# A layer norm, gated scan and ternary feed-forward kernel on one core: head and first tile in another order

## The chip, the cores and the metric

The kernel runs on one core of a Trainium2 chip. Its engines are PE (matmul), DVE (vector), ACT (scalar functions), POOL (GpSimd) and SP, which issues most DMAs; each works through its own instruction list in order and waits on semaphores. The metric is device time in microseconds, the median of several runs. Before the change it is 221.49 us (three runs, 221.26 to 221.65).

## The reference

The input is X with four batches of 1024 rows of 256. For each row, `xn = layernorm(X)`, and `z = layernorm(xn) * gamma + beta`. Then

```
A  = sigmoid(z Wa' + ba)          # gate
P  = cumprod(A)                   # along the 1024 rows
h  = P * (h0 + cumsum((z Wb' + bb) / (P + 1e-8)))
mix = (z Wc' + bc) * h + xn
ffn = gelu(xn T(W1)' + b1) T(W2)' + b2     # exact gelu, 1024 hidden
out = X + mix + ffn
```

where `T(W)` rounds `W / mean|W|` to -1, 0 or 1.

## The kernel before, in words

A tile is one batch (1024 rows, L; eight blocks of 128 rows). Every matmul product is kept exact to more than f16 by splitting an operand into a high and a low f16 part (`z_hi`, `z_lo`, `x_hi`, `x_lo`, `w_hi`, `w_lo`, `g_hi`, `g_lo`). There is no planner: the order on each engine is written out by hand, and PSUM is four slots of 128x1024 f32 (`slot[0]` to `slot[3]`) that are handed round.

**PE, per tile** (lines 646 to 678): eight up blocks (`up`, L603: 8 matmuls each, into `slot[f % 2]`, in tile 0 into all four slots in turn), six projections (`project`, L536: 12 matmuls each; two for the gate, two "in", two "read"), the transposes of the mixed state (`turn_mixed`, L613: 16), and 64 + 64 down matmuls with `g_hi` and `g_lo` (`down`, L618). The projections for the gate of tile t+1 run near the end of tile t. In tile 0 all four "in" and "read" projections (lines 574 to 580) stand ahead of the first up block, and `project_gates(1)` between the two down passes. DVE's `finish` (L838) adds the down sums to the residual rows, and SP stores them.

**The head of tile 0.** DVE takes statistics (`bn_stats`, L691) and moments, POOL the `-0.5` powers (L310, by halves of the tile), DVE the norm `zn` (L715), PE transposes it (L522), ACT makes `z_hi` (L412), DVE `z_lo` (L750). Weights are transposed on PE (L515), scaled to `w_hi` by ACT (L407), and DVE makes `w_lo` (L743). DVE then makes `xn` for tile 0 (`first_norm`, L715) ahead of `w_lo` of Wb and Wc. POOL makes `x_hi_rows` (L343) and the ternary weights (`ternary`, L350 to L356); `x_hi`, `x_lo`, `w1T` and `w2T` come by DMA transposes from SP's queue.

**The gated scan.** ACT makes the gate (L434); DVE scans it to `keep` (`decay`, L803), ACT turns that into a weight by a logarithm (L441) and a sigmoid (L445); DVE multiplies (`term`, L813), scans (`advance`, L823) and multiplies by the read projection (`read`, L830); ACT's `mixed` (L469) scales.

**Feed-forward.** ACT applies Gelu (L481) to each up block and copies it to `g_hi` (L465); POOL subtracts for `g_lo` (L364). There are four gelu buffers.

**For the next tile** DVE makes `xn` (L715), POOL `zn` (L323), ACT `z_hi_rows` and `x_hi_rows` (L451, L458), DVE `z_lo_rows` and `x_lo_rows` (L758), and SP's queue transposes all four by DMA. In tile 0 this stands on POOL between its fourth and fifth `g_lo`, and on ACT behind the last gelu.

## Time and profile before

| | us |
|---|---|
| median of three runs | 221.49 |
| the profiled execution, its whole time | 223.4 |
| its span, from first to last instruction | 221.6 |
| PE busy | 197.4 (89%) |
| DVE, ACT, POOL busy | 138.7, 137.9, 139.7 |

One execution was traced. Times in the trace count from the span's start. "Busy" is time with an instruction running; an idle gap is put down to the engine whose semaphore ended it. Matmul records of a row overlap a little, so starts, not ends, are compared below.

### The profile page before, as it was taken

What the parts mean: (1) busy time and instruction counts of PE and PEld (TensorE: products, weight loads), DVE (VectorE), ACT (ScalarE), POOL (GpSimd) and SP (SyncE); (2) the same over time, 40 slices, a digit from 0 to 9 for tenths busy, and PEclk for the clock granted to TensorE, in tenths of its full rate; (3) what the DMA queues carried; (4) which work ended last, traced back from release to release, by engine and by line L of the source; (5) the groups of instructions that cost most, each with busy time, mean ns of one, the idle gap of its engine ahead of it and who ended that gap; (6) DMA issues with size and microseconds to landing.
All of it is one profiled execution on the core that took longest, in us unless ns stands there. A gap on an engine that the chain in (4) does not pass through costs nothing.

```text
span 221.6 us, 3068 instructions
## 1 busy us (share of the span) xinstructions
PE 197.4 (89%) x1190; PEld 119.6 (54%) x1190; DVE 138.7 (63%) x215; ACT 137.9 (62%) x129; POOL 139.7 (63%) x117
## 2 busy tenths in 40 slices
PE   5779099769792899999999999999999999999994
PEld 4545044323491367444449884444489844445983
DVE  3798999993369966986996249667143316262022
ACT  2168338449973069989399865693998345648200
POOL 1676603987999999659839980399296005671900
PEclk9969979999999599999999999999999999999999
DMA  6789946540009904650063037500540220000014
GB/s 193 236 295 227 274 82 115 169 95 0 3 1 197 182 4 142 142 95 3 1 128 61 3 121 163 95 3 0 97 92 3 95 95 3 0 0 0 3 47 142
DMA packets 44197, 19.99 MB, mean 90 GB/s; under 512 B 33796, under 2 KB 43928, under 8 KB 44184
## 3 DMA queue, kind: packets, MB, share of 16 engines
q1 hardware_dynamic: 43728, 19.40, 36.3%
q10 hardware_dynamic: 456, 0.40, 0.6%
q8 instruction: 9, 0.15, 0.3%
q14 instruction: 4, 0.03, 0.1%
HBM read 7.22 MB, written 4.19 MB: 52 GB/s over the span
## 4 chain that ended last, share of the span: by engine, by line
PE 68%; DVE 13%; POOL 6%; issue 5%; DMA 4%; ACT 2%; SPq 0%; DVEq 0%
PE slot L536 24%; PE slot L618 22%; PE slot L603 19%; DVE state L823 3%; DVE xn L715 3%; PE slot L613 2%; DMA rows<-in_L_attn_X_dram 2%; POOL rsqrts L310 2%; DMA z_hi<-z_hi_rows 2%; POOL zn L323 2%; POOL g_lo L364 2%; DVE keep L803 1%; DVE x_lo_rows L758 1%; DVE w_lo L743 1%; ACT z_hi_rows L451 1%
## 5 line engine op out<-in xcount | busy, mean ns | idle before, releaser
L364 POOL TENSOR_TENSOR g_lo<-gelu,g_hi 128x1024 f16<-128x1024 f32 x32 | 77.6, 2449 | 49.3 <-ACT g_hi L465 49.3
L481 ACT ACTIVATE gelu<-slot,par 128x1024 f32<-128x1024 f32 x32 | 35.5, 1111 | 35.1 <-PE slot L603 35.0
L603 PE MATMUL slot<-x_hi,w1T 128*128 128x512 f16 x128 | 38.1, 379 | 4.1 <-DVE state L830 3.1
L603 PE MATMUL slot<-x_lo,w1T 128*128 128x512 f16 x128 | 38.1, 379 | 0.0
L536 PE MATMUL slot<-z_hi,w_hi 128*128 128x512 f16 x96 | 27.2, 406 | 10.7 <-DVE w_lo L743 5.3
L465 ACT CAST g_hi<-gelu 128x1024 f16<-128x1024 f32 x32 | 32.5, 1042 | 0.0
L838 DVE TENSOR_TENSOR rows<-slot,rows 128x512 f32<-128x512 f32 x16 | 10.9, 689 | 32.1 <-PE slot L618 32.1
L618 PE MATMUL slot<-w2T,g_hi 128*128 128x256 f16 x256 | 29.3, 273 | 0.0
L618 PE MATMUL slot<-w2T,g_lo 128*128 128x256 f16 x256 | 28.6, 273 | 0.0
L536 PE MATMUL slot<-z_hi,w_lo 128*128 128x512 f16 x96 | 26.9, 402 | 0.0
L618 PEld LDWEIGHTS slot<-w2T,g_lo 128*128 128x128 f16 x256 | 25.0, 98 | 3.1
L618 PEld LDWEIGHTS slot<-w2T,g_hi 128*128 128x128 f16 x256 | 25.1, 98 | 2.8
L536 PE MATMUL slot<-z_lo,w_hi 128*128 128x512 f16 x96 | 26.0, 391 | 0.0
L715 DVE TENSOR_SCALAR xn<-rows,minus_mean,rsqrts 128x256 f32<-128x256 f32 x32 | 19.5, 677 | 7.0 <-POOL rsqrts L310 7.0
L603 PEld LDWEIGHTS slot<-x_hi,w1T 128*128 128x128 f16 x128 | 12.2, 98 | 19.4 <-DVE state L830 4.1
L536 PEld LDWEIGHTS slot<-z_hi,w_hi 128*128 128x128 f16 x96 | 9.6, 103 | 22.9 <-issue 8.1
L603 PEld LDWEIGHTS slot<-x_lo,w1T 128*128 128x128 f16 x128 | 12.5, 98 | 15.1
L803 DVE TENSOR_TENSOR_SCAN keep<-gate,slot 128x1024 f32<-128x1024 f32 x8 | 18.0, 2278 | 0.7 <-ACT gate L434 0.3
L333 POOL TENSOR_SCALAR rows<-rows,shift,growth 128x256 f32<-128x256 f32 x32 | 17.4, 559 | 0.0
L536 PEld LDWEIGHTS slot<-z_hi,w_lo 128*128 128x128 f16 x96 | 9.9, 103 | 12.9 <-issue 2.8
L813 DVE SCALAR_TENSOR_TENSOR slot<-slot,bias_scaled,keep 128x1024 f32<-128x1024 f32 x6 | 7.7, 1292 | 14.4 <-PE slot L536 14.3
L536 PEld LDWEIGHTS slot<-z_lo,w_hi 128*128 128x128 f16 x96 | 9.7, 101 | 12.4 <-issue 1.9
(83 smaller groups left out, 244.7 us busy)
## 6 DMA issues: line engine op xcount, KB each, us to landing
out_dram<-rows SPq DMA_DIRECT2D x16, 256.0 KB, 2.1
rows<-in_L_attn_X_dram SPq DMA_DIRECT2D x3, 1024.0 KB, 6.1
rows<-in_L_attn_X_dram SPq DMA_DIRECT2D x4, 256.0 KB, 4.2
g_hi<-in_L_ffn_W_dram SPq DMA_DIRECT2D x1, 1024.0 KB, 5.7
gate<-in_L_ffn_W_dram SPq DMA_DIRECT2D x1, 1024.0 KB, 4.8
gelu<-in_L_attn_Wa_dram ACTq DMA_DIRECT2D x1, 256.0 KB, 4.3
gelu<-in_L_attn_Wb_dram SPq DMA_DIRECT2D x1, 256.0 KB, 6.0
gelu<-in_L_attn_Wc_dram SPq DMA_DIRECT2D x1, 256.0 KB, 6.0
```

Source lines behind the costliest of these rows:

```text
L333: nc.gpsimd.tensor_scalar(r, r, shift[:, t, s:s + 1], growth[:, t, s:s + 1], ALU.add, ALU.mult).then_inc(residual_done, 1)
L364: nc.gpsimd.tensor_tensor(g_lo[:, f, :], gelu[:, f % G_BUFFERS, :], g_hi[:, f, :], ALU.subtract).then_inc(g_lo_done, 1)
L465: nc.scalar.copy(g_hi[:, f, :], gelu[:, f % G_BUFFERS, :]).then_inc(g_hi_done, 1)
L481: nc.scalar.activation(gelu[:, f % G_BUFFERS, :], up_slot(t, f)[:], ACT.Gelu, bias=par[:, B1 + f:B1 + f + 1], scale=1.0 / ROW_SCALE).then_ ...
L536: mm = nc.tensor.matmul(dst[:, c], w[:, k, j * P:(j + 1) * P], z[:, half_subs(half), k, :], start=(n == 0), stop=(n == len(passes) - 1))
L603: mm = nc.tensor.matmul(dst[:, c], w1T[:, f, k, :], xs[:, half_subs(half), k, :], start=(k == 0 and n == 0), stop=(k == KB - 1 and n == 1))
L618: return nc.tensor.matmul(pair_sums(s // 2)[:, s % 2 * D:(s % 2 + 1) * D], g[:, f, s * P:(s + 1) * P], w2T[:, f, :], start=False, stop=sto ...
L715: nc.vector.tensor_scalar(dst[:, s, :], tile_rows(t, s, 1), minus_mean[:, t, s:s + 1], rsqrts[:, t, which, s:s + 1], ALU.add, ALU.mult).th ...
L803: nc.vector.tensor_tensor_scan(keep[:, e, :], gate[t % 2][:, e, :], gate_slot(t, 0)[:, 0:1].broadcast_to([P, L]), 1.0, ALU.mult, ALU.add). ...
L813: nc.vector.scalar_tensor_tensor(dst, in_slot(t, e)[:], bias_scaled[:, KB + e:KB + e + 1], keep[:, e, :], ALU.add, ALU.mult).then_inc(term ...
L823: nc.vector.tensor_tensor_scan(state[:, e, :], gate[t % 2][:, e, :], src, state0_scaled[:, e:e + 1], ALU.mult, ALU.add).then_inc(state_don ...
L838: nc.vector.tensor_tensor(r, pair_sums(i), r, ALU.add).then_inc(out_done, 1)
```

## The change

**Loads.** Wa and beta go to SP's queue, Wb and Wc ahead of W1; W2 comes as two halves and the ternary work and the W1 transposes go by halves.
**First norms.** Of the first four `zn` blocks of tile 0, DVE makes two and ACT two, before the second half's moments. The weights' transposes come in two lots ahead of the gate matmuls. The gate matmuls run by halves of the tile, those with `z_hi` first.
**Tile 0's x.** POOL makes `xn`; PE transposes it, ACT and DVE make `x_hi` and `x_lo` from PSUM (no DMA transposes).
**Order on PE in tile 0.** One "in" and one "read" projection come ahead of the up blocks; the second "in" and "read" stand behind up blocks 5 and 6. All up blocks use `slot[0]` and `slot[1]`. In every tile `turn_mixed` moves from ahead of the down matmuls into the pass with `g_lo`, two transposes behind each block's eight matmuls.
**Scan of tile 0.** The sigmoid behind the logarithm becomes a Tanh on ACT (`balance`) between the first gelus, and `0.5 x + 0.5` on POOL (`keep_of`).
**Lows and norms.** There are five gelu buffers. DVE makes `g_lo` of tile 0's blocks 3 to 5; POOL makes tile 1's `xn` there, DVE tile 1's `zn` (with the powers copied to PSUM). The residual's shift is worked out on POOL with two operations in place of four on DVE. The last tile's last block has its own PSUM place, add and store.

Added lines and context, cut and moved eight columns to the left; the lines taken out stand in the kernel above.

```diff
+G_BUFFERS = 5
 PIECES = 4
+VECTOR_LOWS = (3, 6)
...
     for i in range(PIECES):
         sp.dma_start(tile_rows(0, i * n, n).rearrange("p (s d) -> p s d", d=D),
                      x_rows[:, 0, i * n:(i + 1) * n, :]).then_inc(piece_loaded[i], 16)
+    sp.dma_start(w_proj[:, 0:KB, :], Wa.rearrange("(k p) d -> p k d", p=P)).then_inc(proj_loaded[0], 16)
+    sp.wait_ge(piece_loaded[PIECES - 3], 16)
     for i, w in ((1, Wb), (2, Wc)):
         sp.dma_start(w_proj[:, i * KB:(i + 1) * KB, :],
                      w.rearrange("(k p) d -> p k d", p=P)).then_inc(proj_loaded[i], 16)
+    sp.dma_start(beta_rows[:], beta.rearrange("(a d) -> a d", a=1).broadcast_to([P, D])).then_inc(beta_loaded, 16)
+    sp.dma_start(w1_rows.rearrange("p (f d) -> p f d", d=D),
+                 W1.rearrange("(f p) d -> p f d", p=P)).then_inc(w1_loaded, 16)
+    for k in range(KB):
+        sp.dma_start(w2_rows[:, k * FF:(k + 1) * FF], W2[k * P:(k + 1) * P, :]).then_inc(w2_loaded[k], 16)
...
+    sp.wait_ge(w1_loaded, 16)
     load_x(1)
+    for h in range(2):
+        sp.wait_ge(w1_ternary, h + 1)
+        sp.dma_start_transpose(w1T[:, h * FB // 2:(h + 1) * FB // 2].rearrange("p f k q -> p (f k) q"),
+                               w1_tern[:, h * L:(h + 1) * L]).then_inc(w1_turned[h], 16)
     load_x(2)
     for k in range(KB):
+        sp.wait_ge(w2_ternary, k + 1)
         sp.dma_start_transpose(w2T[:, :, k * P:(k + 1) * P], w2_tern[:, k * FF:(k + 1) * FF]
                                ).then_inc(w2_turned, 16)
+    load_x(3)
...
+    def keep_of(e):
+        pool.wait_ge(balance_done, e + 1)
+        nc.gpsimd.tensor_scalar(keep[:, e, :], keep[:, e, :], 0.5, 0.5, ALU.mult, ALU.add).then_inc(keep_done, 1)
...
     norm_rsqrts(0, slice(0, HSUBS), 4)
     norm_rsqrts(0, slice(HSUBS, SUBS), 8)
     pool.wait_ge(zn_done, SUBS)
+    first_norm(0)
     ternary(0, w1_rows, w1_tern, w1_rounded, w1_ternary)
+    ternary(1, w2_rows, w2_tern, w2_rounded, w2_ternary, between=keep_of)
+    norm_rsqrts(1, slice(0, SUBS), 12)
+    keep_of(1)
+    for f in range(VECTOR_LOWS[0]):
+        low_gelu(0, f)
+    first_norm(1)
+    for f in range(VECTOR_LOWS[1], FB):
+        low_gelu(0, f)
+    residuals(0)
     for t in range(TILES):
+        if t >= 1:
+            for f in range(FB):
+                low_gelu(t, f)
...
+    act.wait_ge(first_shift_made, 1)
+    for s in range(HSUBS // 2, HSUBS):
+        nc.scalar.activation(zn[:, s, :], tile_rows(0, s, 1), ACT.Identity,
+                             bias=first_shift[:, s - HSUBS // 2:s - HSUBS // 2 + 1],
+                             scale=rsqrts[:, 0, 1, s:s + 1]).then_inc(zn_done, 1)
     act.wait_ge(gamma_ready, 1)
+    high_weights(turned_first, 0, KB, 1)
+    high_first(0, z_turned, slot[2], z_hi[0], z_hi_first)
+    high_weights(turned_rest, KB, NPROJ, 2)
+    high_first(1, z_turned, slot[3], z_hi[0], z_hi_first)
+    magnitude_sums(0, w1_rows, magnitudes, w1_loaded)
+    def first_gates():
+        act.wait_ge(bias_ready, 1)
+        for h in range(2):
+            for e in range(KB):
+                act.wait_ge(first_gate_summed, KB * h + e + 1)
+                mm = nc.scalar.activation(gate[0][:, e, h * HALF:(h + 1) * HALF], first_gate(h, e), ACT.Sigmoid,
+                                          bias=bias_gate[:, e:e + 1], scale=1.0 / PROJ_SCALE)
+                mm.then_inc(gate_done if h == 1 else first_gate_done, 1)
...
+        nc.scalar.activation(keep[:, e, :], keep[:, e, :], ACT.Tanh, scale=0.5).then_inc(balance_done, 1)
...
+    first_gates()
+    high_first(0, x_turned, x_turn_slot[0], x_hi, x_hi_first)
+    for k in range(KB):
+        half = slice(k * FF, (k + 1) * FF)
+        magnitude_sums(1 + k, w2_rows[:, half], magnitudes[:, half], w2_loaded[k])
+    high_first(1, x_turned, x_turn_slot[1], x_hi, x_hi_first)
+    for e in range(KB):
+        log(0, e)
     for t in range(TILES):
         for f in range(FB):
             act.wait_ge(up_summed, FB * t + f + 1)
             n = FB * t + f - G_BUFFERS + 1
             if n > 0:
+                wait_low(act, n)
+            nc.scalar.activation(gelu[:, f % G_BUFFERS, :], slot[f % 2][:], ACT.Gelu,
                                  bias=par[:, B1 + f:B1 + f + 1], scale=1.0 / ROW_SCALE).then_inc(gelu_done, 1)
+            if t == 0 and f < KB:
+                balance(f)
+            elif t == 0 and f < G_BUFFERS:
+                g_high(t, f - KB)
+                if f == G_BUFFERS - 1:
+                    g_high(t, f - 1)
+            elif f >= 1:
+                g_high(t, f - 1)
+            if t + 1 < TILES and f == (5 if t == 0 else 1):
+                high_z(t + 1)
+            if 1 <= t < TILES - 1 and f == 3:
                 high_x(t + 1)
+            if t >= 1 and f == 4:
                 mixed(t, 0)
         g_high(t, FB - 1)
         if t == 0:
             high_x(1)
+            mixed(0, 0)
+        mixed(t, 1)
         if t + 1 < TILES:
             gates(t + 1)
+            for e in range(KB):
+                log(t + 1, e)
             keeps(t + 1)
...
+    def project_gates_half(h, parts):
+        for e, low_z in ((e, low_z) for low_z in parts for e in range(KB)):
+            if low_z:
+                pe.wait_ge(z_lo_first, h + 1)
+                if h == 1 and e == 0:
+                    average_magnitude(0, 1, slot[3][:, 0:1])
+            for n, (w, z) in enumerate(((w_hi, z_lo[0]),) if low_z else ((w_hi, z_hi[0]), (w_lo, z_hi[0]))):
+                for k in range(KB):
+                    mm = nc.tensor.matmul(first_gate(h, e), w[:, k, e * P:(e + 1) * P], z[:, half_subs(h), k, :],
+                                          start=(not low_z and n == 0 and k == 0), stop=(low_z and k == KB - 1),
+                                          skip_group_check=True)
+            if low_z:
+                mm.then_inc(first_gate_summed, 1)
...
+    keep_warm(18)
     pe.wait_ge(par_loaded, 16 * 6)
     nc.tensor.transpose(slot[1][:, 0:NPAR], par_rows[:], ident[0:NPAR, 0:NPAR]).then_inc(par_turned, 1)
+    keep_warm(8)
+    turn_weights(turned_first, 0, 1)
+    keep_warm(6)
+    pe.wait_ge(zn_done, HSUBS)
+    turn_half(0, zn, slot[2], z_turned)
+    pe.wait_ge(gamma_ready, 1)
+    turn_weights(turned_rest, 1, 3)
+    keep_warm(1)
     pe.wait_ge(proj_lo, KB)
     pe.wait_ge(par_ready, 1)
     pe.wait_ge(z_hi_first, 1)
+    project_gates_half(0, (False,))
+    pe.wait_ge(zn_done, SUBS)
+    turn_half(1, zn, slot[3], z_turned)
+    project_gates_half(0, (True,))
+    pe.wait_ge(z_hi_first, 2)
+    project_gates_half(1, (False, True))
+    pe.wait_ge(xn_done, HSUBS)
+    pe.wait_ge(mean_floored, 1)
+    turn_half(0, xn, x_turn_slot[0], x_turned)
+    pe.wait_ge(xn_done, SUBS)
+    pe.wait_ge(first_gate_done, KB)
     pe.wait_ge(proj_lo, 2 * KB)
+    turn_half(1, xn, x_turn_slot[1], x_turned)
+    pe.wait_ge(gate_done, KB)
+    project(0, in_slot, KB).then_inc(in_summed, 1)
+    average_magnitude(1, 1 + KB, slot[0][:, HALF:HALF + 1])
+    pe.wait_ge(x_lo_first, 1)
+    project(0, read_slot, 2 * KB).then_inc(read_summed, 1)
...
+            if t >= 1 and f == 1:
+                project_in(t, 0)
+            elif t >= 1 and f == 3:
+                project_read(t, 0)
+            if f == 5:
+                project_in(t, 1)
+            if f == (6 if t == 0 else 5):
+                project_read(t, 1)
         if 1 <= t < TILES - 1:
             project_gates(t + 1)
         if t == 0:
             pe.wait_ge(w2_turned, 16 * KB)
         for h in range(2):
             pe.wait_ge(gelu_done, FB * t + FB - 1 + h)
+            if last_block(t, (h + 1) * HSUBS - 1):
+                pe.wait_ge(state_done, KB * TILES)
             for f in range(FB):
                 pe.wait_ge(g_hi_done, FB * t + f + 1)
                 for s in range(h * HSUBS, (h + 1) * HSUBS):
+                    down(t, s, f, g_hi)
         if t == 0:
             project_gates(1)
+        wait_low(pe, FB * t + FB)
         for s in range(SUBS):
             for f in range(FB):
+                down(t, s, f, g_lo)
+            if s == 0:
+                pe.wait_ge(mixed_done, KB * t + 2)
+            mm = turn_mixed(t, s)
+            if s % 2 == 1 or last_block(t, s + 1):
...
+    def second_norm():
+        dve.wait_ge(rsqrts_done, 3)
+        dve.wait_ge(read_done, 1)
+        nc.vector.tensor_copy(read_slot[:, 0:SUBS], rsqrts[:, 1, 1, :]).then_inc(rsqrts_placed, 1)
+        dve.wait_ge(rsqrts_placed, 1)
+        dve.wait_ge(moments_done, 12)
+        dve.wait_ge(z_turned, 2)
+        for s in range(SUBS):
+            nc.vector.scalar_tensor_tensor(zn[:, s, :], tile_rows(1, s, 1), minus_mean[:, 1, s:s + 1],
+                                           read_slot[:, s:s + 1].broadcast_to([P, D]),
+                                           ALU.add, ALU.mult).then_inc(zn_done, 1)
...
+    statistics(0, 0, HSUBS)
+    moments(0, 0, HSUBS, slice(0, HSUBS))
+    statistics(0, HSUBS, SUBS)
+    dve.wait_ge(rsqrts_done, 1)
+    dve.wait_ge(moments_done, 1)
+    nc.vector.tensor_tensor(first_shift[:], minus_mean[:, 0, HSUBS // 2:HSUBS], rsqrts[:, 0, 1, HSUBS // 2:HSUBS],
+                            ALU.mult).then_inc(first_shift_made, 1)
+    for s in range(HSUBS // 2):
+        norm(zn, 1, 0, s, zn_done)
+    moments(0, 1, SUBS, slice(HSUBS, SUBS))
     dve.wait_ge(par_turned, 1)
     nc.vector.tensor_copy(par[:], slot[1][:, 0:NPAR]).then_inc(par_ready, 1)
+    low_weights(turned_first, 0, KB, 0)
+    dve.wait_ge(beta_loaded, 16)
+    sum_beta(0, KB)
+    dve.wait_ge(rsqrts_done, 2)
+    dve.wait_ge(zn_done, HSUBS)
+    for s in range(HSUBS, SUBS):
+        norm(zn, 1, 0, s, zn_done)
     low_first(0, z_hi[0], z_lo[0], slot[2], z_hi_first, z_lo_first)
+    dve.wait_ge(par_ready, 1)
+    bias_of_gate()
+    nc.vector.tensor_scalar(par_scaled[:], par[:, PROJ_BIAS:STATE0 + KB], PROJ_SCALE, None,
+                            ALU.mult).then_inc(par_scaled_made, 1)
+    sum_beta(KB, 2 * KB)
     low_first(1, z_hi[0], z_lo[0], slot[3], z_hi_first, z_lo_first)
+    low_weights(turned_rest, KB, NPROJ, KB)
     scale(0, slot[3][:, 0:1])
+    sum_beta(2 * KB, NPROJ)
     place_zero(0)
     decay(0, 0)
+    low_first(0, x_hi, x_lo, x_turn_slot[0], x_hi_first, x_lo_first)
     decay(0, 1)
+    scale(1, slot[0][:, HALF:HALF + 1])
+    low_first(1, x_hi, x_lo, x_turn_slot[1], x_hi_first, x_lo_first)
+    biases_scaled()
     statistics(1)
     moments(1, 2, 2 * SUBS)
+    dve.wait_ge(bias_ready, 2)
     for t in range(TILES):
         if t >= 1:
             finish(t - 1, PAIRS - 1)
+        else:
+            term(0, 0)
+            advance(0, 0)
+            read(0, 0)
+        if t == 0:
+            second_norm()
+        elif t + 1 < TILES:
             first_norm(t + 1)
         if t >= 1:
             term(t, 0)
             advance(t, 0)
             read(t, 0)
+            if t + 1 < TILES:
+                low_z(t + 1)
+        term(t, 1)
+        advance(t, 1)
+        read(t, 1)
+        if t == 0:
+            low_z(1)
+            for f in range(*VECTOR_LOWS):
+                low_gelu(f)
+        if t + 2 < TILES:
+            statistics(t + 2)
         if t + 1 < TILES:
             low_x(t + 1)
+        if t >= 1 and t + 2 < TILES:
             moments(t + 2, t + 3, SUBS * (t + 3))
         if t + 1 < TILES:
             place_zero(t + 1)
             for e in range(KB):
                 decay(t + 1, e)
+        if t == 0:
+            moments(2, 3, SUBS * 3)
         for i in range(PAIRS - 1):
             finish(t, i)
```

## Rows read from the trace of the kernel before

**Rows 1.** The page, part 1: busy us (share) and instructions of each engine.
```profile
PE 197.4 (89%) x1190; PEld 119.6 (54%) x1190; DVE 138.7 (63%) x215; ACT 137.9 (62%) x129; POOL 139.7 (63%) x117
```

**Rows 2.** Windows: length, busy PE, PEld, DVE, ACT, POOL; PE clock, DMA share, GB/s.
```profile
14.68:27.35 12.67, 7.37 (x37) 3.90 (x37) 11.61 (x19) 9.04 (x10) 9.03 (x8) 0.90 1.06 274
...
39.12:58.80 19.68, 14.49 (x65) 5.92 (x64) 12.59 (x24) 14.29 (x15) 17.54 (x7) 1.00 0.27 73
...
72.58:87.39 14.81, 14.81 (x88) 9.26 (x89) 11.28 (x21) 7.84 (x7) 14.71 (x19) 0.82 0.43 97
87.39:132.46 45.07, 45.07 (x282) 27.63 (x280) 32.15 (x43) 37.55 (x34) 35.54 (x34) 1.00 0.32 71
```

**Rows 3.** Waits of PE: engine, line, who ended them; total us, times, longest.
```profile
PE slot L536 <- DVE w_lo L743: 5.3, 1, 5.3
PE slot L536 <- issue: 4.8, 1, 4.8
...
PE slot L613 <- ACT state L469: 1.6, 2, 1.1
```

**Rows 4.** The chain that ended last: start us, us, what.
```profile
19.72 6.26 DVE xn L715 x4
...
72.58 7.99 PE slot L536 x24
80.57 6.99 PE slot L618 x64
87.56 3.45 PE slot L603 x16
91.01 2.59 PE slot L536 x12
...
116.91 0.87 PE slot L613 x8
```

**Rows 5.** Timelines of DVE and POOL: start us, us, engine, line, operation.
```profile
6.49 1.66 POOL L310 TENSOR_TENSOR rsqrts<-with_eps,minus_half 128x8 f32<-128x8 f32 x1 [4.80 <-DVE with_eps L711]
...
9.21 1.38 DVE L715 TENSOR_SCALAR zn<-rows,minus_mean,rsqrts 128x256 f32<-128x256 f32 x4
...
19.82 2.05 POOL L350 TENSOR_SCALAR g_hi<-g_hi,per_scale 128x2048 f32<-128x2048 f32 x1 [1.95 <-DVE per_scale L791]
...
56.01 2.91 POOL L310 TENSOR_TENSOR rsqrts<-with_eps,minus_half 128x16 f32<-128x16 f32 x1
...
79.17 2.29 DVE L803 TENSOR_TENSOR_SCAN keep<-gate,slot 128x1024 f32<-128x1024 f32 x1
...
218.36 0.69 DVE L838 TENSOR_TENSOR rows<-slot,rows 128x512 f32<-128x512 f32 x1 [1.05 <-PE slot L618]
```

**Rows 6.** Groups by line: busy us, mean ns of one, idle before.
```profile
L481 ACT ACTIVATE gelu<-slot,par 128x1024 f32<-128x1024 f32 x32 | 35.5, 1111 | 35.1 <-PE slot L603 35.0
...
L481 ACT ACT_TABLE_LOAD x4 | 5.1, 1283 | 0.1
...
L465 ACT CAST g_hi<-gelu 128x1024 f16<-128x1024 f32 x32 | 32.5, 1042 | 0.0
...
L364 POOL TENSOR_TENSOR g_lo<-gelu,g_hi 128x1024 f16<-128x1024 f32 x32 | 77.6, 2449 | 49.3 <-ACT g_hi L465 49.3
...
L323 POOL TENSOR_SCALAR zn<-rows,minus_mean,rsqrts 128x256 f32<-128x256 f32 x24 | 13.2, 565 | 0.3
...
L823 DVE TENSOR_TENSOR_SCAN state<-gate,state_scaled,slot 128x1024 f32<-128x1024 f32 x6 | 14.1, 2347 | 0.2
...
L830 DVE SCALAR_TENSOR_TENSOR state<-slot,bias_scaled,state 128x1024 f32<-128x1024 f32 x8 | 10.3, 1284 | 5.9 <-PE slot L536 5.7
```

**Rows 7.** DMA issues: issuing queue, count, size, median us to landing.
```profile
gelu<-in_L_attn_Wb_dram SPq DMA_DIRECT2D x1, 256.0 KB, 6.0
...
w2T<-g_lo SPq DMA_TRANSPOSE x2, 3.2
...
z_lo<-z_lo_rows SPq DMA_TRANSPOSE x3, 4.2
```

More of the change, by code:

```diff
@@ L135, in build @@
         w1_loaded = sem("w1_loaded")
-        w2_loaded = sem("w2_loaded")
+        w2_loaded = [sem(f"w2_loaded{k}") for k in range(KB)]
         out_stored = sem("out_stored")
@@ L533, in project @@
                 for n, (w, z, k) in enumerate(passes):
-                    for half in halves:
+                    for half in range(2):
                         c = slice(half * HALF, (half + 1) * HALF)
@@ L596, in up @@
                 else:
                     pe.wait_ge(gelu_done, FB * t + f - 1)
-                dst = up_slot(t, f)
-                for k in range(KB):
-                    for n, xs in enumerate((x_hi, x_lo)):
-                        for half in range(2):
-                            c = slice(half * HALF, (half + 1) * HALF)
-                            mm = nc.tensor.matmul(dst[:, c], w1T[:, f, k, :], xs[:, half_subs(half), k, :],
-                                                  start=(k == 0 and n == 0), stop=(k == KB - 1 and n == 1))
@@ L605, in up @@
-                mm.then_inc(up_summed, 1)
-            def turn_mixed(i):
-                for b in range(2):
-                    s = 2 * i + b
-                    for e in range(KB):
-                        at = b * D + e * P
-                        nc.tensor.matmul(pair_sums(i)[:, at:at + P], state[:, e, s * P:(s + 1) * P], ident[:],
-                                         start=(b == 0 and e == 0), stop=False, is_transpose=True,
-                                         skip_group_check=True)
@@ L617, in down @@
-            def down(s, f, g, stop=False):
-                return nc.tensor.matmul(pair_sums(s // 2)[:, s % 2 * D:(s % 2 + 1) * D], g[:, f, s * P:(s + 1) * P],
-                                        w2T[:, f, :], start=False, stop=stop, skip_group_check=True)
+                if t == 0 and f == FB // 2:
+                    pe.wait_ge(w1_turned[1], 16)
+                dst = slot[f % 2]
+                passes = [(k, n) for k in range(KB) for n in range(2)]
+                if t == 0 and f == 0:
+                    passes = [(k, n) for n in range(2) for k in range(KB)]
@@ new lines, in up @@
+                for k, n in passes:
+                    if t == 0 and f == 0 and (k, n) == (0, 1):
+                        pe.wait_ge(x_lo_first, 2)
+                    for half in range(2):
+                        c = slice(half * HALF, (half + 1) * HALF)
+                        mm = nc.tensor.matmul(dst[:, c], w1T[:, f, k, :], (x_hi, x_lo)[n][:, half_subs(half), k, :],
+                                              start=(k == 0 and n == 0), stop=(k == KB - 1 and n == 1))
+                mm.then_inc(up_summed, 1)
@@ new lines, in turn_mixed, with down @@
+            def turn_mixed(t, s):
+                for e in range(KB):
+                    mm = nc.tensor.matmul(block_sums(t, s)[:, e * P:(e + 1) * P], state[:, e, s * P:(s + 1) * P], ident[:],
+                                          start=False, stop=(e == KB - 1), is_transpose=True, skip_group_check=True)
+                return mm
+            def down(t, s, f, g):
+                opens = g is g_hi and f == 0 and (s % 2 == 0 or last_block(t, s))
+                return nc.tensor.matmul(block_sums(t, s), g[:, f, s * P:(s + 1) * P], w2T[:, f, :], start=opens,
+                                        stop=False, skip_group_check=True)
```

427 lines of the change are left out of this document (163 added, 264 removed).

## The prediction, made before the change was run

> **What bounds the kernel now.** The page's first part comes first: PE is busy 89% of the span [rows 1]. That is an average, so the windows by stage come next. From 87.4 us a tile costs PE 45.07 us, busy in all of them at full clock [rows 2]; there nothing can be won but by fewer matmuls, which this change does not bring. Ahead of 87.4 it is otherwise. PE is idle for 5.3 us of the stretch from 14.68 and 5.2 of that from 39.12, and the stretch from 72.58 runs at a granted clock of 0.82. The waits name the causes [rows 3]: 5.3 us for DVE's `w_lo`, 4.8 us ("issue", with the transposes of `z_lo` still under way) ahead of tile 1's gate projections, 1.6 us for ACT's mixed state. The chain shows why `w_lo` is late: four `xn` norms on DVE, which take 6.26 us while POOL works on W1, stand ahead of it. It also prices the low clock: 24 projection matmuls take 7.99 us from 72.58, where twelve take 2.59 in a warm stretch, so 5.18 for 24 [rows 4]. So what bounds the kernel after 87.4 is PE's work, and before it the order in which DVE, ACT and POOL hand things to PE. I therefore lay out the first tile anew, up to the start of tile 1's up blocks (now 87.4), and carry the rest over.
>
> **Prices of PE work, warm** [rows 4]: an up block 1.73 us (16 matmuls in 3.45), a projection 2.59, a down pass 6.99, eight f32 transposes 0.87. Element-wise prices [rows 6]: Gelu 1.1, a copy to `g_hi` 1.04 (about 1.0 a step when they follow each other), a table load 1.28, POOL's `g_lo` 2.45 and norm 0.57, DVE's advance 2.35, a one-pass operation of 1024 elements 1.28.
>
> **Step 1, the first gate matmul (now 14.68).** POOL's first power ends at 6.49 + 1.66 = 8.15, but DVE starts the norms only at 9.21, behind the second half's moments, and the four take 1.38 to 10.6 [rows 5]. Now two (0.7) stand on DVE right behind the power and two on ACT beside them; with the small product that ACT needs (about 0.2) they end near 9.2: 1.4 earlier. Those two on ACT have no row: from 0.35 (DVE's) to 1.04 (a copy four times as wide); I take 0.45, and `w_hi`, queued behind them on ACT, still comes in time. The first gate matmuls no longer wait for `z_lo`, an operation of about 1.2 (by the 1.28 above). 14.68 - 1.4 - 1.2 = 12.1. PE's own list agrees: transposes of four blocks and of eight weight tiles, 0.87 each, behind a warm-up that ends near 9.8. The price is the second power, half a microsecond later; the second half of `zn` is not needed before 13.8. The weights' transposes wait on PE for Wb and Wc, and all gate matmuls stand behind them. The loads' issue moves from 7.3 to about 4.6, and they take 6.0 to land [rows 7]: 10.6 to 11.2, about when PE comes to them; 0 to 1 us may be lost here, I take 0. W1 now lands behind them, and its first reader is at 16.6. Further down SP's queue the loads of tiles 1, 2 and 3 stand before and between the W1 and W2 transposes; their statistics start at 28, 53 and in tile 1, so they cost nothing unless a ternary weight is 20 us late.
>
> **Step 2, up to the first "in" projection (now 27.35).** The four slow `xn` norms leave DVE for POOL, which makes eight in 8 x 0.57 = 4.5, to about 18; `w_lo` is done at about 18.5. From 12.1: eight half-gate matmuls 1.7 (+0.8, since in this place the clock was low before, 0.90 on the mean [rows 2]), a turn 0.9, four low ones 0.9 (16.4). ACT makes the second `z_hi` by 16.6, PE eight more by 18.4. Then it waits for ACT's sum of |W1|, 2.0 behind that `z_hi`, to 18.9; four low ones end at 19.8. Two turns of `xn` bring PE to 21.6, when ACT's four half sigmoids (0.6 each) are done too. So "in" starts at 21.7: 5.7 earlier.
>
> **Step 3, the first up block (now 39.12).** Two projections of 2.59 stand ahead of it instead of four, and the mean of |W2| (0.3): 27.2, 11.9 earlier. What it waits for: two scans with a low part between them, done at 26.3 on DVE; the halved W1, three POOL operations of about 1.0 (2.05 for the whole, [rows 5]) behind the scale at 19.4, and a transpose of 3.2 [rows 7], at 25.9. The scans read their second input from PSUM; such a scan took 2.29 beside a busy POOL [rows 5].
>
> **Step 4, tile 0's up blocks.** ACT is late next: `x_hi` ends at 25.2; a load, two logarithms and a load make it 29.9, and Gelu 0 ends at 31.0, while PE has two blocks ready at 30.7. From here ACT sets the pace at about two operations a block: PE's up 2 to 5 end at 32.8, 34.7, 36.7, 38.8; "in" 41.4, up 6 43.1, "read" 45.7, up 7 47.4. The other engines' due times: the first term needs the balanced weight (POOL, 33.2, between W2's operations); DVE's chain term, advance, read (1.3 + 2.35 + 1.3) ends at 38.2, its eight norms at 41.5, ahead of the "read" projection at 43.1. POOL's list (W2's six halves, two `keep_of` of about 1, the power 2.91 [rows 5], three `g_lo`) ends at 45.5; Gelu 7, at 47.5, needs the third. POOL's `xn` for tile 1 then ends at 50, the last `g_lo` at 55, and the pass that reads it starts at 59.8.
>
> **Step 5, to tile 1.** High downs 7.0 and 0.2 of waiting for `g_hi` (54.6), two gate projections 5.2 (59.8), low downs 7.0, sixteen transposes 1.75: 68.6 instead of 87.4, 18.8 less. The 4.8 us wait for `z_lo` should go: DVE's low part (2.3) follows its second read at 47.0, SP's transpose takes 4.2 [rows 7], so 53.6 to 54 against 54.6, which is close. Interleaved, the 16 transposes may show their weight loads: none to 0.14 each, 0 to 2.2 a tile. Groups of eight showed none, the nearest row: I take 0.
>
> **Step 6, the end.** The last tile's wait for the mixed state (1.6 - 1.1 = 0.5 [rows 3]) goes; the last add, 0.69 for 512 columns [rows 5], is halved (about 0.3): 0.8 less. The smaller store has no row, 0 to 0.5; I leave it out.
>
> **Sum.** 221.6 - 18.8 - 0.8 = 202.0 of span. To this I add 0.9 for what the layout leaves out: DVE's products with beta have two SBUF inputs and run beside POOL, and a DVE norm beside POOL took 6.26/4 = 1.57 us [rows 4] where it takes 0.35 alone [rows 5]; one such meeting in the head delays all behind it. 202.9. The profiled execution took 223.4 around a span of 221.6, and the median of the runs is 221.49, practically the span: 203.0 predicted.
>
> On that meeting the Trainium skill (SBUF - State Buffer, Who interferes with whom) says that the vector engine and GpSimd share one port pair as an exclusive lock, which a vector instruction takes if it has two SBUF inputs or runs in a two-port mode, and not with one SBUF input. The 1.57 against 0.35 agrees, and so does the 2.29 of the scan. By it DVE's three `g_lo` would each wait out one of POOL's; that stays within the time to 59.8, so it doesn't change the sum.
>
> **Rivals.**
> *Tanh needs a table of its own.* A Copy runs between Gelus without a load, but whenever Sigmoid, logarithm and Gelu follow each other the trace loads one (four loads ahead of Gelus, 1.28 each [rows 6]); Tanh has no row. If it loads, there are four loads more, around two Tanhs, just where ACT sets the pace: 4 x 1.28 = 5.1, 208. For it speaks that Tanh is a table function like those; against it only Copy's case, and the loads are 0 or 4. The forecast takes 0, so this stays as its bound above. 10%. The Trainium skill (ScalarE: Activation LUTs, Table sets: the hidden batching unit) names tanh with the sets of exp and sigmoid and gives Gelu a set of its own; by that list this rival holds. No row here shows it.
>
> *The head comes later than laid out.* Some twenty handovers are each put at their earliest. Three or four of them late by a microsecond (Wb and Wc, |W1|, the POOL lock) give +3.5: 206.5. 17%.
>
> *Tile 1's gate projections wait again.* If `z_lo` comes late, as now, up to 4.8 us of wait and 7.99 - 5.18 = 2.8 of low clock stay: +7.6, 210.5. It decides once DVE's low part ends later than about 50. For it: only some 0.8 of slack. Against it: nothing but one read stands ahead. 8%.
>
> *Slower: the clock stays low in tile 0.* With up blocks paced by ACT, PE idles a little at each. At 1.2 instead of 2.4 GHz every microsecond of PE work costs one more; tile 0 holds some 53 of them. The gain is lost if 19 run slow; if all do, 203 + 53 = 256, and with half, 229. Against it: from 39.12 to 58.80 PE idled 5.2 us in pieces, at a clock of 1.00; it fell only around waits of about 5 us [rows 2, 3]. 3%.
>
> *The change doesn't do what it says:* a wait that I overlook in tile 0 gives back all of it, about 221.5. 2%.
>
> **How the numbers follow.** The forecast (200.8 to 205) has 60%, the rivals 10, 17, 8, 3 and 2. The time is the forecast's, 203.0. The range 200.5 to 208.5 takes in the late head and the loads and leaves out the last three rivals, a short tail below and part of the late head. Below 200.5 the first tile would have to lose two of the 3.5 us of waits that the layout has. 0.2%, 0.4 us, is what a measurement can tell from no change: faster 0.95, same 0.02, slower 0.03.
>
> **What would show it.** Right: first gate matmul near 12, first "in" near 22, first up block near 27, Gelu 0 ending near 31, tile 1's up blocks from 69 and 45.07 a tile from there. Wrong: table loads around the Tanhs, an idle PE of over 2 us ahead of tile 1's gate projections, a granted clock well below 1 between 27 and 69, or tiles 1 and 2 longer than 45.1.

## The result, and the profile after

The changed kernel takes 203.11 us (median of four runs, 202.92 to 203.93) against 221.57 for the kernel before beside it: a ratio of 0.918, 95% interval 0.915 to 0.920. The forecast was 203.0, with a range of 200.5 to 208.5. Ratios, here and below, leave out a run that is over 1.5% above the fastest of its kernel, medians do not. The profiled execution took 202.92, with a span of 201.1.

Part 1 of its page, in the columns of [rows 1]:

```profile
PE 193.8 (96%) x1205; PEld 119.1 (59%) x1205; DVE 134.6 (67%) x195; ACT 139.4 (69%) x136; POOL 137.8 (69%) x129
```

PE is busy 96% instead of 89%, with 15 instructions more in 3.6 us less: what went is idle time and low clock. The windows show where, in the columns of [rows 2]; the stretches are bounded by the first gate matmul, the first "in" projection, the first up block, the high downs, and the first up blocks of tiles 1, 2 and 3:

```profile
11.37:20.05 8.68, 8.35 (x50) 5.09 (x51) 7.47 (x22) 6.90 (x10) 6.66 (x10) 1.00 0.74 261
20.05:25.59 5.54, 5.54 (x30) 2.72 (x28) 5.50 (x6) 5.51 (x8) 5.23 (x6) 1.00 0.25 47
25.59:45.60 20.01, 19.69 (x90) 8.27 (x89) 19.61 (x34) 19.18 (x19) 19.68 (x17) 1.00 0.62 157
45.60:66.70 21.10, 21.07 (x169) 16.52 (x168) 20.17 (x28) 15.69 (x14) 20.05 (x17) 1.00 0.55 99
66.70:112.91 46.21, 45.24 (x283) 27.52 (x281) 36.57 (x39) 36.10 (x33) 42.60 (x46) 1.00 0.34 78
112.91:157.98 45.07, 45.07 (x283) 27.57 (x280) 24.74 (x23) 33.36 (x30) 22.40 (x18) 1.00 0.32 71
```

The granted clock is 1.00 in all six, where 0.90 and 0.82 stood before [rows 2]. Tile 1's up blocks begin at 66.70 instead of 87.39, 20.7 earlier. Of these 20.7, 3.3 are won by the first gate matmul, 4.0 more by the first "in" projection, 6.2 more by the first up block and 7.2 behind it. Of the 6.2, 5.2 are two projections of 2.59 that now stand between the up blocks: this work was moved, not saved, and the stretch that took it in is still shorter, 41.1 instead of 48.3, since it fills time in which PE idled. Tile 2 takes the 45.07 us of before; tile 1 takes 46.21, which is new. PE's waits name the reason, in the columns of [rows 3]:

```profile
PE slot L644 <- DMA gamma_rows<-in_L_attn_gamma_dram: 2.1, 1, 2.1
PE slot L616 <- DMA z_lo<-z_lo_rows: 1.0, 1, 1.0
```

The 5.3 us for `w_lo`, the 4.8 ahead of tile 1's gate projections and the 1.6 for the mixed state are gone. The first wait left lies ahead of all work; the second lies in tile 1, ahead of tile 2's gate projections. Its cause stands in the timelines of DVE and POOL (start, us, operation):

```profile
79.07 1.28 DVE L940 SCALAR_TENSOR_TENSOR state<-slot,bias_scaled,state 128x1024 f32<-128x1024 f32 x1 [2.45 <-PE slot L616]
80.27 7.34 DVE L869 SCALAR_TENSOR_TENSOR z_lo_rows<-zn,z_hi_rows 128x2048 f16<-128x2048 f32 x1
```

```profile
77.06 8.41 POOL L410 TENSOR_TENSOR g_lo<-gelu,g_hi 128x1024 f16<-128x1024 f32 x4
85.83 3.77 POOL L410 TENSOR_TENSOR g_lo<-gelu,g_hi 128x1024 f16<-128x1024 f32 x1 [0.36 <-ACT g_hi L532]
```

`z_lo_rows`, 2.57 us long in tile 0, takes 7.34 here: it begins during the second of four `g_lo` on POOL that follow one another without a gap, and ends 2.1 us after the last of them. The four keep their 2.1 us each; the next one, beside the end of DVE's operation, takes 3.77. In the kernel before `z_lo_rows` stood behind DVE's norms, ahead of the term, and POOL's `g_lo` came later; now it stands behind the first read.

The sum of the two traces: 20.7 to tile 1, less 1.1 in tile 1, plus 1.0 at the end (from tile 3's first up block to the span's end 43.1 instead of 44.1) is 20.6, and the spans differ by 221.6 - 201.1 = 20.5, the same but for rounding. The medians differ by only 18.5; experiment 9 deals with the other 2.0.

### The profile page after: what moved, and what is told of

The parts are those of the page before. It is cut to its first block, busy times and chain, and to the rows that moved or that the text cites. A ratio compares the mean times of both kernels' runs of the same rounds, so it can differ in the third digit from the quotient of the medians.

```text
span 201.1 us, 3117 instructions
## 1 busy us (share of the span) xinstructions
PE 193.8 (96%) x1205; PEld 119.1 (59%) x1205; DVE 134.6 (67%) x195; ACT 139.4 (69%) x136; POOL 137.8 (69%) x129
## 4 chain that ended last, share of the span: by engine, by line
PE 74%; ACT 12%; DVE 5%; DMA 4%; issue 2%; POOL 1%; ACTq 0%; SPq 0%; DVEq 0%; POOLq 0%
PE slot L723 26%; PE slot L616 23%; PE slot L709 19%; DVE z_lo_rows L869 4%; PE slot L716 3%; ACT gelu L553 3%; DMA z_lo<-z_lo_rows 2%; ACT g_lo L464 2%; DMA rows<-in_L_attn_X_dram 1%; ACT g_hi L532 1%; ACT gate L483 1%; ACT keep L499 1%; PE slot L600 1%; ACT keep L511 1%; PE slot L630 1%
## 5 line engine op out<-in xcount | busy, mean ns | idle before, releaser
L410 POOL TENSOR_TENSOR g_lo<-gelu,g_hi 128x1024 f16<-128x1024 f32 x29 | 65.7, 2286 | 39.1 <-ACT g_hi L532 39.1
L723 PE MATMUL slot<-w2T,g_lo 128*128 128x256 f16 x256 | 33.2, 273 | 0.0
L616 PE MATMUL slot<-z_hi,w_hi 128*128 128x512 f16 x88 | 22.6, 379 | 1.0 <-DMA z_lo<-z_lo_rows 1.0
L616 PE MATMUL slot<-z_lo,w_hi 128*128 128x512 f16 x88 | 22.6, 379 | 0.0
L616 PE MATMUL slot<-z_hi,w_lo 128*128 128x512 f16 x88 | 22.6, 379 | 0.0
L933 DVE TENSOR_TENSOR_SCAN state<-gate,par_scaled,slot 128x1024 f32<-128x1024 f32 x8 | 18.8, 2347 | 0.3
L369 POOL TENSOR_SCALAR rows<-rows,growth,shift 128x256 f32<-128x256 f32 x32 | 17.4, 560 | 0.4
L344 POOL TENSOR_TENSOR rsqrts<-with_eps,minus_half 128x16 f32<-128x16 f32 (+1 forms) x5 | 12.0, 2405 | 7.8 <-DVE with_eps L816 7.8
L379 POOL TENSOR_SCALAR xn<-rows,minus_mean,rsqrts 128x256 f32<-128x256 f32 x16 | 14.3, 904 | 1.7 <-DVE zn L820 1.7
L940 DVE SCALAR_TENSOR_TENSOR state<-slot,bias_scaled,state 128x1024 f32<-128x1024 f32 x8 | 10.3, 1284 | 7.5 <-PE slot L616 7.3
```

The costliest lines, as they stand in the source:

```text
L344: nc.gpsimd.tensor_tensor(rsqrts[:, t, :, c], with_eps[:, t, :, c], minus_half[:, :, c], ALU.pow).then_inc(rsqrts_done, 1)
L369: nc.gpsimd.tensor_scalar(r, r, growth[:, t, s:s + 1], shift[:, t, s:s + 1], ALU.mult, ALU.add).then_inc(residual_done, 1)
L379: nc.gpsimd.tensor_scalar(xn[:, s, :], tile_rows(t, s, 1), minus_mean[:, t, s:s + 1], rsqrts[:, t, 0, s:s + 1], ALU.add, ALU.mult).then_in ...
L410: nc.gpsimd.tensor_tensor(g_lo[:, f, :], gelu[:, f % G_BUFFERS, :], g_hi[:, f, :], ALU.subtract).then_inc(g_lo_done, 1)
L616: mm = nc.tensor.matmul(dst[:, c], w[:, k, j * P:(j + 1) * P], z[:, half_subs(half), k, :], start=(n == 0), stop=(n == len(passes) - 1))
L723: return nc.tensor.matmul(block_sums(t, s), g[:, f, s * P:(s + 1) * P], w2T[:, f, :], start=opens, stop=False, skip_group_check=True)
```

## The experiments

My theory after the result: the gain is idle PE time and low clock ahead of tile 1, which had several causes one behind the other (DVE's norms beside POOL, the projections, `z_lo` late), so that each step taken back costs its own wait again; and the port that DVE and POOL share makes a small delay large. Rivals: one wait (`w_lo`) was most of it; or PE's work hides these parts. Not taken back, so shown by the landmarks alone, are the order of projections and up blocks, the gate matmuls by halves, the transposes of tile 0's x on PE and the interleaved `turn_mixed`. The last column of the table is the ratio's difference from the unaltered changed kernel's, times 222.2 us, since the time of the kernel before drifted from 222.2 to 222.9 between the three sets. The unaltered changed kernel itself had a ratio of 0.918 in the result and has 0.915 here, 0.7 us apart, so differences under 1 us rest on the traces too.

| kernel | median us | ratio to before (95%) | against the changed kernel |
|---|---|---|---|
| a_again (changed, unaltered) | 203.20 | 0.915 (0.911 to 0.918) | |
| a_z_early | 202.43 | 0.911 (0.908 to 0.914) | -0.8 |
| a_sigmoid | 208.93 | 0.940 (0.935 to 0.945) | +5.7 |
| a_xn_dve | 205.81 | 0.924 (0.921 to 0.927) | +2.0 |
| a_xn_dve_beside | 209.34 | 0.939 (0.937 to 0.942) | +5.5 |
| a_lows_pool | 210.21 | 0.943 (0.941 to 0.946) | +6.4 |
| a_lows_pool_z | 204.60 | 0.919 (0.915 to 0.922) | +0.9 |
| a_z1_late | 206.59 | 0.925 (0.920 to 0.931) | +2.4 |
| a_in_f3 | 205.87 | 0.925 (0.919 to 0.931) | +2.3 |
| b_wlo_first (before, one step) | 221.67 | 0.997 (0.993 to 1.000) | |

**1. The low z early in tiles 1 and 2 (a_z_early)**

```
 elif t + 1 < TILES:
     first_norm(t + 1)
+    low_z(t + 1)
 ...
     read(t, 0)
-    if t + 1 < TILES:
-        low_z(t + 1)
```

Expected: 

> The changed kernel with the subtraction for the next tile's low z (and its transpose on ScalarE's DMA queue) directly behind the next tile's z norms on VectorE again, ahead of the term and the reads, in tiles 1 and 2. Theory (in the changed kernel it stands behind a read and falls beside four GpSimd subtractions without a gap, which hold the port that the two engines share: 7.34 us instead of 2.3, its transpose issued at 87.64 and landed at 91.9, and TensorE waits 1.0 us for it ahead of tile 2's gate projections): the subtraction takes 2.3 to 4.6 us, the wait is gone, tile 1 takes 45.1 us instead of 46.4, and the time falls by 0.9 to 1.3 us to some 202.0. Rival A (TensorE was ahead there and the wait is given back by the end): 0 within 0.2. Rival B (VectorE's term and reads now come late by the 2.3 us and hold up the up blocks): 0.5 to 2 us slower.

Measured 202.43, 0.8 less than the unaltered kernel in the same set (a little under the 0.9 to 1.3), which repeated its slow subtraction (7.27 us) and a tile 1 of 46.10. The lines of the variant:

```profile
75.75 2.52 DVE L869 SCALAR_TENSOR_TENSOR z_lo_rows<-zn,z_hi_rows 128x2048 f16<-128x2048 f32 x1 [2.63 <-ACT z_hi_rows L517]
```

```profile
68.02:113.10 45.08, 45.08 (x283) 27.56 (x281) 34.10 (x39) 36.07 (x33) 41.98 (x45) 1.00 0.35 80
```

Subtraction, wait and tile are as the theory has them, so the wait is not given back (rival A); the term, advance and read behind it keep their times (1.28, 2.35, 1.28) beside five `g_lo` on POOL, so rival B falls. The intervals of the two ratios overlap, so the 0.8 rests on the traces as much as on the times. This version has the lowest median of all.

**2. All of tile 0's low halves on POOL (a_lows_pool), and the same with the early z (a_lows_pool_z)**

```
-VECTOR_LOWS: DVE makes g_lo of blocks 3 to 5
+POOL makes all eight, DVE none
```

Expected of the first: 

> The changed kernel with all of tile 0's low Gelu halves on GpSimd, none on VectorE. Theory A (GpSimd's list is what limits tile 0's low down pass: three subtractions of 2.1 to 2.4 us more come ahead of the last one): the low down blocks wait, 2 to 5 us slower. Theory B (the three on VectorE held the shared port and GpSimd's xn of tile 1 took 9.42 us instead of 4.5 beside them; what is taken away there comes back): within 1 us of the changed kernel. We hold A the likelier at 2 to 1.

Measured +6.4, outside both. The low downs waited 1.65 us for POOL's `g_lo`, less than A has it, and POOL's `xn` took 6.37 us instead of 9.42, as B has it. The larger part came in tile 1, in DVE's, POOL's and PE's lines:

```profile
83.02 10.24 DVE L866 SCALAR_TENSOR_TENSOR z_lo_rows<-zn,z_hi_rows 128x2048 f16<-128x2048 f32 x1
```

```profile
80.61 10.50 POOL L407 TENSOR_TENSOR g_lo<-gelu,g_hi 128x1024 f16<-128x1024 f32 x5
```

```profile
97.81 1.86 PE L613 MATMUL slot<-z_hi,w_hi 128*128 128x512 f16 x4 [4.03 <-DMA z_lo<-z_lo_rows]
```

```profile
97.81:103.80 5.99, 5.99 (x16) 2.13 (x17) 5.93 (x18) 3.11 (x3) 2.71 (x2) 0.54 0.32 59
```

POOL has five `g_lo` in a row here instead of four, `z_lo_rows` begins during the second and ends about 2.1 us behind the last, PE waits 4.03 instead of 1.0, and behind that the clock is 0.54 for 6 us. Tile 1 takes 51.94. To test that chain, both edits at once.

Expected: 

> Two edits at once: tile 0's low Gelu halves all on GpSimd (alone 210.2 us, 7.0 over the changed kernel) and the subtraction for the next tile's low z early in tiles 1 and 2 (alone 0.8 under it). Theory (of the 7.0 only 1.7 is the low pass's own wait for GpSimd; the rest follows in tile 1, where GpSimd's late list stands without a gap beside the low z, which took 10.24 us, so that TensorE waited 4.0 us for it and ran 7 us behind that at a clock of 0.62): with the low z early the second wait and the low clock are gone, and what is left is 1.7 to 2.5 us over the early variant, 204 to 205. Rival (GpSimd's load itself is too much, and its list comes late wherever it is looked at): 208 to 210 still.

Measured 204.60, 1.7 over a_z_early by the ratios. The 1.65 us wait for POOL is there, tile 1 takes 45.07, no wait for `z_lo`. So 1.7 of the 6.4 is POOL's load and the rest the meeting in tile 1 with the low clock behind it.

**3. Tile 0's xn on DVE, in one go (a_xn_dve) and in the old order (a_xn_dve_beside)**

```
-first_norm(0)               # POOL, eight norms
+norm(xn, 0, 0, s, xn_done)  # DVE: a_xn_dve all eight, then low_weights, scale(0)
+                            # a_xn_dve_beside: four, scale(0), four, low_weights
```

Expected of the first: 

> The changed kernel with tile 0's eight xn norms on VectorE again, in one go ahead of the low halves of the later weights, instead of on GpSimd. Theory (the norms' own time on VectorE is small when GpSimd is not at work beside them; the change gained less by moving them than by parting the two engines): about 0.35 us each, 2.8 us in all, so the low weights and x's low rows are some 2.8 us later, the first up block comes between 0 and 2.8 us later than 25.59 and the time rises by 0 to 2.8 us, most likely 1.5. Rival (the norms on VectorE were the cost of the kernel before at this place): 5 us or more.

Expected of the second: 

> The changed kernel with tile 0's eight xn norms on VectorE as in the kernel before: four, the scaling of the averages, four more, and only then the low halves of the later weights, so that they fall beside GpSimd's work on the same tile. Theory (the port that VectorE and GpSimd share stretches such norms from 0.35 to about 1.5 us): 5 to 6 us slower, the clock falls while TensorE waits for the low weights, and it stands 2 to 4 us behind the variant with all eight norms in one go. Rival (the order alone counts, there is no such stretching here): the same time as that variant to 0.5 us.

Measured +2.0 and +5.5. DVE's norms, first of the one, then of the other:

```profile
17.13 2.66 DVE L819 TENSOR_SCALAR xn<-rows,minus_mean,rsqrts 128x256 f32<-128x256 f32 x8
```

```profile
17.19 1.37 DVE L819 TENSOR_SCALAR xn<-rows,minus_mean,rsqrts 128x256 f32<-128x256 f32 x4
18.48 0.15 DVE L899 TENSOR_SCALAR scales<-slot 128x1 f32<-128x1 f32 x1
18.66 0.17 DVE L901 RECIPROCAL per_scale<-scales 128x1 f32<-128x1 f32 x1
18.74 3.79 DVE L819 TENSOR_SCALAR xn<-rows,minus_mean,rsqrts 128x256 f32<-128x256 f32 x4
```

0.33 us each in one go; 0.95 for the four that fall beside POOL's ternary work, which their own `scale(0)` sets off. PE then waits 3.83 us for `w_lo` (in the other variant 2.10, for the mean), and PE's windows behind the two waits show the clock, the variant in one go first:

```profile
21.30:26.00 4.70, 4.68 (x23) 3.98 (x24) 4.66 (x9) 2.70 (x4) 4.27 (x4) 0.66 0.01 3
```

```profile
24.00:30.00 6.00, 6.00 (x20) 3.34 (x21) 5.96 (x8) 3.46 (x3) 1.74 (x2) 0.56 0.61 136
```

The same eight norms on the same engine differ by 3.5 us through their place alone; the rival without stretching falls, and so does the first one's (5 us or more). In the traces, 3.9 apart in span, 2.8 lie ahead of tile 1 and 1.1 in tile 1, where PE waits 1.0 for `z_lo` as in the changed kernel; in the variant in one go `z_lo_rows` takes 4.37, the wait is absent and tile 1 takes 45.07. That hides part of this variant's price: its first up block came at 30.16, 3.6 later than in a_again and later than the theory allowed.

**4. The one step in the kernel before (b_wlo_first)**

```
-first_norm(0, HSUBS, SUBS)
 low_weights(...)            # Wb, Wc
+first_norm(0, HSUBS, SUBS)
```

Expected: 

> The kernel before with one step alone: the low halves of the later weights ahead of the last four xn norms on VectorE, so that TensorE's wait of 5.3 us for them (the largest of the page) is shorter by the 4 norms' 6 us. Theory (several limits lie in a row there; the norms and x's low rows, moved back by the low weights, are next, and set the first up block): the wait goes but under 1 us of the time, 0 to 1 us faster. Rival (that one wait is what the change gained there): 5 to 6.6 us faster.

Measured 221.67 against 222.40, 0.8 less by the ratio, whose interval (0.993 to 1.000) ends at no change. The largest wait of the old page is gone; in its place PE waits for the mean of |W1|, DVE's scan and the first term:

```profile
PE slot L536 <- DVE keep L803: 2.3, 1, 2.3
PE slot L536 <- DVE scales L789: 2.0, 1, 2.0
PE slot L603 <- DVE state L813: 1.3, 1, 1.3
```

The first up block starts at 38.55 instead of 39.12, less of a difference than between the two traces of the unaltered kernel (40.42 in the second). The last four norms still take 4.73 us beside POOL. The rival (5 to 6.6) falls: a wait's length was not its worth here.

**5. Sigmoid instead of Tanh in tile 0 (a_sigmoid)**

```
+keeps(0)                    # ahead of the first gelu: table load, two sigmoids
 for t in range(TILES):
 ...
-    balance(f)              # Tanh behind gelus 0 and 1; keep_of on POOL goes too
```

Expected: 

> The changed kernel with tile 0's gates by Sigmoid again, both ahead of the first Gelu as before, in place of the Tanh between the Gelus and the products and powers on VectorE and GpSimd that go with it; one load of a table of 1.28 us and two Sigmoids of about 1.1 us are so put ahead of Gelu 0. Theory (in tile 0's first up blocks ScalarE sets TensorE's pace: up block n+2 waits for Gelu n and its casts): Gelu 0 begins 1.3 to 3.2 us later than 28.20 and all behind it, up blocks 2 to 7 too, and the time rises by 1.3 to 3.2 us. Rival (TensorE bounds these stages and has slack to hide it, or VectorE's and GpSimd's relief gives it back): within 0.3 us.

Measured +5.7, more than either. ACT's and PE's lines:

```profile
27.15 1.28 ACT L503 ACT_TABLE_LOAD   x1
28.44 2.00 ACT L503 ACTIVATE keep<-keep 128x1024 f32<-128x1024 f32 x2
30.46 1.28 ACT L551 ACT_TABLE_LOAD   x1
```

```profile
32.93 1.03 PE L707 MATMUL slot<-x_hi,w1T 128*128 128x512 f16 x2 [3.48 <-ACT gelu L551]
```

```profile
32.93:36.03 3.10, 3.10 (x8) 1.11 (x9) 3.03 (x3) 0.95 (x1) 2.43 (x1) 0.55 0.71 152
```

The mechanism is right: a load and two sigmoids (3.3 us) put Gelu 0 at 31.76 instead of 28.20, and PE waits 3.48. I left out what follows: eight matmuls then take 3.10 us at a clock of 0.55. The wait for `z_lo` in tile 1 also grew, from 1.0 to 1.4. The other runs (206.7, 207.5 and 211.0 of span against this execution's 205.7) lost more.

**6. Tile 1's low z behind DVE's g_lo (a_z1_late)**

```
-low_z(1)
 for f in range(*VECTOR_LOWS):
     low_gelu(f)
+low_z(1)
```

Expected: 

> The changed kernel with the subtraction for tile 1's low z behind VectorE's three low Gelu halves in tile 0 instead of ahead of them. Theory (the rival of the prediction in which tile 1's gate projections wait again): it ends at 52 instead of 48.1, its transpose lands 4.3 later at 56 to 57, TensorE waits 3 to 4.5 us ahead of the gate projections of tile 1, its clock falls behind that wait, and the time rises by 4 to 7 us. Rival (the wait is there but is given back, or the clock holds): 0 to 4 us.

Measured +2.4, below the theory, with a wide spread: 205.24, 205.69, 207.49 and, not in the ratio, 208.48. The transpose is issued at 52.2 and PE waits 3.20 us, as expected; the clock is what differs. The two short runs list a mean clock of 1.00, the others 0.99 and 0.98. The profiled execution is the longest; its window behind the wait:

```profile
56.51:62.90 6.39, 6.39 (x16) 2.33 (x17) 2.87 (x1) 2.92 (x3) 6.29 (x9) 0.53 0.80 150
```

So that wait costs some 2 us by itself, and 2 to 3 more only when the clock falls.

**7. The second "in" projection two up blocks earlier (a_in_f3)**

```
-if f == 5:
+if f == (3 if t == 0 else 5):
     project_in(t, 1)
```

Expected: 

> The changed kernel with tile 0's second "in" projection two up blocks earlier, behind up block 3 instead of 5. Its slot comes free when VectorE's advance ends at 35.9, and TensorE would come to it at 33.3. Theory (in tile 0's up blocks TensorE has no slack: 19.69 of 20.01 us busy): it waits 2.6 us there, and the time rises by 2 to 3 us; ScalarE, which then gets up blocks 4 to 7 late, gives nothing back. Rival A (ScalarE sets the pace of the up blocks, as the prediction has it, and takes the wait up): within 0.5 us. Rival B (the clock falls behind the wait): 4 us or more.

Measured +2.3. PE waits for DVE's advance and starts the high downs at 48.29 instead of 45.60:

```profile
35.90 1.04 PE L616 MATMUL slot<-z_hi,w_hi 128*128 128x512 f16 x4 [2.71 <-DVE state L933]
```

Nothing between takes it up, so rival A falls. In the profiled execution the clock stays at 1.00 behind this wait (span 203.2); two of the four runs list 0.99 and are 1.7 and 2.6 us longer.

**8. The changed kernel again (a_again)** 

> The changed kernel unaltered, so that the variants of it stand beside a time from the same chip. By every theory 203.1 us, 0.917 to 0.918 of before, with a span of 201 to 202; tile 1 (its first up block to tile 2's) 46.4 us, the VectorE subtraction for tile 2's low z in tile 1 again near 7 us instead of the 2.3 to 2.6 that it takes alone.

 It took 203.20, span 201.9; its head was a microsecond later than in the first trace (tile 1 from 67.69), all else the same to about 0.1.

**9. The kernel before again (b_again)**

Expected: 

> The kernel before unaltered, profiled once more. The timed runs of the changed kernel are 1.8 us longer than their spans; if that holds of before too, its runs of 221.5 us have spans near 219.7, and the profiled execution on which the prediction rests (span 221.6, 223.4 in all) was 1.9 us longer than a usual one. Theory: the difference lies in the stretches in which TensorE's clock is below full (27 to 31 us and 72 to 87 us), so that the span is 219 to 220.5 and tile 0 shorter by 1 to 2 us. Rival (the 1.9 us is overhead of that execution outside the stages): the same stages to 0.3 us each.

The theory's number failed: this execution had a span of 221.3 and took 223.13, as the first had 221.6 and 223.4, both with a mean clock of 0.969. But the seven timed runs beside it list spans of 219.6 to 221.4 at clocks of 0.967 to 0.977 and are 1.7 or 1.8 us longer than their spans throughout. So both traces of the kernel before show long executions, and most of the timed runs list a higher mean clock; that the low clock makes the difference, and in which stretches, was not settled. The 20.5 us between the traces is thus some 2 us more than the change gained.

## Why the prediction was right

| landmark, us | before | predicted | after |
|---|---|---|---|
| first gate matmul (step 1) | 14.68 | 12.1 | 11.37 |
| first "in" projection (2) | 27.35 | 21.7 | 20.05 |
| first up block (3) | 39.12 | 27.2 | 25.59 |
| Gelu 0 ends (4) | | 31.0 | 29.3 |
| high downs begin (4, 5) | | 47.4 | 45.60 |
| gates of tile 1 begin (5) | | 54.6 | 52.79 |
| first up block of tile 1 (5) | 87.39 | 68.6 | 66.70 |

**Steps 1 to 3** are right in kind; the forecast was 0.7 us too late by step 1 and 1.6 by steps 2 and 3. Part of the 0.7 is that the first power ended at 7.70 instead of 8.15: before, DVE's first four statistics stood still 0.31 us for a second load of X, and now they did not. (Wb took 3.8 us to land where I had carried over 6.0 from [rows 7], but I had taken no loss for it.) The rest is step 2's 0.8 us for a cold clock in the gate matmuls, which was not needed: it was 1.00. POOL's eight `xn` took 4.83 (priced 4.5), `w_lo` ended at 17.8 (18.5). Experiments 3 and 4 bear out the reason: the norms' place cost, and only with the other moves does taking it away pay.

**Step 4** had the pace right. Tanh between Gelus loads no table, in ACT's timeline:

```profile
28.20 1.11 ACT L553 ACTIVATE gelu<-slot,par 128x1024 f32<-128x1024 f32 x1
29.22 1.05 ACT L511 ACTIVATE keep<-keep 128x1024 f32<-128x1024 f32 x1
30.16 1.10 ACT L553 ACTIVATE gelu<-slot,par 128x1024 f32<-128x1024 f32 x1
```

That rival (208, 10%) is gone. The Trainium skill (ScalarE: Activation LUTs, Table sets: the hidden batching unit), by whose list it would hold, names tanh with the sets of exp and sigmoid and not with Gelu's; the measurement decides. ACT's pace shows only as 0.2 us of gap ahead of up blocks 2 to 5, 1.95 apart; over the whole stretch PE is busy 19.69 of 20.01. So the two are nearly level there and neither has slack: 2.7 us of wait put in on PE (experiment 7) and 3.3 of work on ACT (experiment 5) both came through in full.

**Step 5** held, with less slack than the 0.8 I had: `z_lo` was issued at 48.1 and took 4.3 to land, at 52.4, and the gates begin at 52.79 without a wait. Its rival (+7.6) I tried in experiment 6: a wait of 3.2, and 2.4 us in the median, because the clock's fall, which I had counted as sure, happened in some of the runs. The interleaved transposes show 0.22 per two beside 0.87 per eight downs, so nothing. What failed is the carry-over of "45.07 a tile from there": the change also puts `z_lo_rows` of tiles 1 and 2 behind a read, and I did not lay out POOL's list beside it. In tile 1 that costs 1.0 of wait, by experiment 1; a tile longer than 45.1 was one of the signs of being wrong that I had named.

**Step 6**: predicted 0.8, measured 1.0, the last add 0.42.

**The sum** came out to 0.1 us by luck, by two errors that cancel. The layout, with its 0.9 of allowance, gave a span of 202.9 and the runs have 201.1 to 202.0. But then I set the median at "practically the span", since 221.49 stood beside a span of 221.6. Every run is 1.7 to 1.9 us longer than its own span; the trace of before was simply a long execution (experiment 9). Taken rightly the layout would have given about 204.7, against 203.1: 1.6 too much, still in the range. Up to tile 1 it was 1.9 too late, 1.6 of it from steps 1 to 3, and the allowance of 0.9 was not used; the 1.1 that tile 1 took over gave part of that back.

The rival with the low clock in tile 0 didn't occur, but what it rests on is real: in experiments 2, 3, 5 and 6 waits of 2.1 to 4.0 us were followed by stretches at 0.53 to 0.66, most or all of them at 1.2 instead of 2.4 GHz. That the clock "fell only around waits of about 5 us" is too narrow.

## What to carry to other kernels

Where several engines hand work to a PE that should never idle, price a wait together with what runs behind it at the low clock, and don't price it at its own length: removing the largest wait alone gained 0.8 us, and bringing back small ones cost 2 to 6. Before moving a two-input DVE operation, look at what POOL has in store at that time: put it where POOL's list has a gap or has not begun, since in the middle of a row it may have to wait for the row's end. And compare medians with medians and spans with spans; a trace can be a long execution.
